# Preparing seven of eight query tiles inside the cross-attention loop, and splitting the first keys on ScalarE and VectorE

### What does this kernel compute?

```python
x = x + xattn(layernorm(x), ctx, ctx, mask)      # 32 query heads of 16, 8 key heads, t = 1601
x = x + latent_attention(layernorm(x), ...)      # 128 heads
x = x + ffn_fp8(layernorm(x), ...)               # 512 -> 1792 -> 512
# xattn: scores = einsum('bsgrd,btgd->bgrst', q, k) / 4 + mask; softmax; einsum('bgrst,btgd->bsgrd', probs, v)
```

### What was edited?

The first block keeps query tile 0 alone; the other 28 quarter tiles ("tasks", 8 heads each) are prepared in the loop, one in every second unit from unit 6 to unit 60. For each task VectorE normalises 128 x 128 numbers, ScalarE writes terms 0 to 2 and 3 to 4, GpSimd forms the rest and term 5, TensorE makes 8 transposes into the bank of `opsum` (free at that time), and ScalarE copies the bank to `q_stackT`; TensorE waits for this copy before it transposes `outT` back. The keys of batch 0 come in two halves, cast by ScalarE and subtracted by VectorE, and only slot 0 is loaded in the first block. The mean and variance of tiles 1 to 7 are taken there too, the last steps of their normalisation factor after unit 0. The loop is written as two loops, of 9 turns with tasks and 11 without.

```diff
--- before.py
+++ after.py
...
+QUARTERS = 4
+TASKS = PAIRS * QUARTERS
+TASK_LOOPS = (TASKS - QUARTERS - 1) // 3
...
-        q_stackT = sb("q_stackT", [STACK, BATCH, HEADS, SEQ], BF16)
+        q_stackT = sb("q_stackT", [STACK, TASKS, 2, 2 * REP, SEQ], BF16)
+        q_mean, q_rstd = sb("q_mean", [P, TASKS]), sb("q_rstd", [P, TASKS])
+        mv = sb("mv", [P, PAIRS, 2])
+        var, std, rstd, newt = (sb(name, [P, PAIRS]) for name in ("var", "std", "rstd", "newt"))
...
+        def load_part(sp, b, g, j, nq):
+
+            row = {3: 0, 2: 3, 1: 5}[nq] * HD
+            sp.dma_start(kslot[j][row:row + nq * HD, 0:CTX_LEN],
+                         kp[bass.ds(b, 1), bass.ds(g, 1), 0:nq].rearrange("o u q d t -> (o u q) d t"),
+                         ).then_inc(slot_loaded[j], 16)
+
+        def load_queries(sp, b, g, j):
+
+            task = b // 2 * QUARTERS + g // 2
+            if task >= QUARTERS:
+                sp.wait_ge(q_evac, task - QUARTERS + 1)
+            heads = slice(g % 2 * REP, g % 2 * REP + REP)
+            sp.dma_start(qslot[j][:].rearrange("p a (h s) -> p (a h) s", s=SEQ),
+                         q_stackT[:, task, b % 2, heads, :]).then_inc(slot_loaded[j], 16)
+
+        def load(sp, b, g, j, first):
 
             i = b * KV_HEADS + g
-            if parts_in is not None:
-                sp.wait_ge(*parts_in)
+            if b > 0:
...
+            xq = sb1("xq", [P, DM])
+            xr = sb1("xr", [P, DM])
+            q_stack = sb1("q_stack", [P, HEADS, NTERM, HD], BF16)
+            qtp = [c1.enter_context(nc.psum_tensor(f"qtp{i}", [STACK, 2 * REP, P], BF16)) for i in range(QUARTERS)]
+            x_groups = ((0, 1), (1, 4), (4, PAIRS))
+            k_halves = (slice(0, K_HALF), slice(K_HALF, CTX_LEN))
...
+                def load_tiles(group):
+                    lo, hi = x_groups[group]
+                    sp.dma_start(X[:, lo:hi], x_tiles[lo:hi].rearrange("t p d -> p t d")).then_inc(x_in[group], 16)
+
+                def store_first(q):
+
+                    if q < 2:
+                        sp.wait_ge(first_cast, 2 * q + 2)
+                    else:
+                        sp.wait_ge(first_rest, 4)
+                    sp.dma_start(kparts[0, q], kpart[q][:]).then_inc(first_stored[q], 16)
+
+                def load_rows(j, nq):
+                    sp.wait_ge(first_stored[nq - 1], 16)
+                    load_part(sp, 0, j, j, nq)
+
+                load_tiles(0)
+                for half in range(2):
+                    sp.dma_start(kfull[:, k_halves[half]], ctx_k[0][:, k_halves[half]]).then_inc(first_in[half], 16)
+                load_tiles(1)
+                load_tiles(2)
                 for half in range(2):
                     sp.dma_start(maskrow[half * SEQ:(half + 1) * SEQ, :], mask).then_inc(mask_in, 16)
-
+                for q in range(3):
+                    store_first(q)
                 for j in range(2):
                     load_v(sp, j, j, True)
-                sp.wait_ge(k_stored, 48)
+                for nq in (1, 2, 3):
+                    load_rows(0, nq)
                 sp.wait_ge(ev_act, 2)
                 sp.wait_ge(ev_dve, 2)
-                for j in range(SLOTS):
-                    load(sp, 0, j, j, True)
+                load_queries(sp, 0, 0, 0)
 
             @block.gpsimd
             def _(pool):
-                load_ctx(pool, 0)
                 nc.gpsimd.memset(ident[:], 0.0).then_inc(id_zero, 1)
...
+                pool.wait_ge(first_rest, 4)
                 load_ctx(pool, 1)
-                for t in range(LATE_THIRD, PAIRS):
-                    pool.wait_ge(q2_ready, t + 1)
-                    nc.gpsimd.tensor_tensor(q_stack[:, t % 2, :, 5, :], third_of(t), q_stack[:, t % 2, :, 3, :],
-                                            ALU.subtract).then_inc(q3_pool, 1)
-                pool.wait_ge(k_in, carrier)
 
...
+                def subtract(q, half):
+
+                    dve.wait_ge(first_cast, 2 * q + half + 1)
+                    dst = kfull if q == 0 else kpart[2]
+                    cols = k_halves[half]
+                    v.tensor_tensor(dst[:, cols], kfull[:, cols], kpart[q][:, cols],
+                                    ALU.subtract).then_inc(first_rest, 1)
+
+                def evac(q):
+                    dve.wait_ge(tr_ready, q + 1)
+                    v.tensor_copy(q_stackT[:, q].rearrange("p b h s -> p h b s"),
+                                  qtp[q][:].rearrange("p h (b s) -> p h b s", b=2)).then_inc(ev_dve, 1)
+
+                qs = xq[:].rearrange("p (h d) -> p h d", d=HD)
+                rs = xr[:].rearrange("p (h d) -> p h d", d=HD)
+                dve.wait_ge(x_in[0], 16)
+                layer_norm(nc, dve, link, X, (0, 1), bn, mv, var, std, rstd, newt, var_ready, std_ready, 1)
+                link(v.tensor_scalar(rstd[:, 0:1], rstd[:, 0:1], float(HD) ** -0.5, None, ALU.mult))
+                subtract(0, 0)
+                link(v.tensor_scalar(xq[:], X[:, 0, :], mv[:, 0, 0:1], rstd[:, 0:1], ALU.subtract, ALU.mult))
+                v.tensor_copy(q_stack[:, :, 0, :], qs).then_inc(q1_ready, 1)
+                subtract(0, 1)
+                dve.wait_ge(first_rest, 2)
+                subtract(1, 0)
+                dve.wait_ge(q1_ready, 1)
+                link(v.tensor_tensor(rs, qs, q_stack[:, :, 0, :], ALU.subtract))
+                v.tensor_copy(q_stack[:, :, 3, :], rs).then_inc(q2_ready, 1)
+                subtract(1, 1)
+                dve.wait_ge(q2_ready, 1)
+                v.tensor_tensor(q_stack[:, :, 5, :], rs, q_stack[:, :, 3, :], ALU.subtract).then_inc(q3_ready, 1)
+                stats(1)
+                for q in (1, 3):
+                    evac(q)
+                stats(2)
+                for t in range(1, PAIRS):
                     last = v.bn_aggr(mv[:, t, :], bn[:, t, :])
                 link(last)
+                v.tensor_scalar(var[:, 1:], mv[:, 1:, 1], EPS, None, ALU.add).then_inc(var_ready, 1)
...
+                def cast(q, half):
+
+                    if q == 0:
+                        act.wait_ge(first_in[half], 16)
+                    else:
+                        act.wait_ge(first_rest, half + 1)
+                    nc.scalar.copy(kpart[q][:, k_halves[half]], kfull[:, k_halves[half]]).then_inc(first_cast, 1)
+
+                def evac(q):
+                    act.wait_ge(tr_ready, q + 1)
+                    nc.scalar.copy(q_stackT[:, q].rearrange("p b h s -> p h b s"),
+                                   qtp[q][:].rearrange("p h (b s) -> p h b s", b=2)).then_inc(ev_act, 1)
+
+                nc.scalar.activation(std[:, 0:1], var[:, 0:1], ACT.Sqrt).then_inc(std_ready, 1)
+                for q in range(2):
+                    for half in range(2):
+                        cast(q, half)
+                act.wait_ge(q1_ready, 1)
+                for term in (1, 2):
+                    nc.scalar.copy(q_stack[:, :, term, :], q_stack[:, :, 0, :]).then_inc(copy_act, 1)
+                act.wait_ge(q2_ready, 1)
+                nc.scalar.copy(q_stack[:, :, 4, :], q_stack[:, :, 3, :]).then_inc(copy_act, 1)
+                for q in (0, 2):
+                    evac(q)
+                act.wait_ge(var_ready, 2)
+                nc.scalar.activation(std[:, 1:], var[:, 1:], ACT.Sqrt).then_inc(std_ready, 1)
...
+        def task_at(i):
+
+            return i // 2 + 1 if 2 * QUARTERS - 2 <= i <= 2 * TASKS - 4 and i % 2 == 0 else None
+
+        norm_h = q_norm[:].rearrange("p (h d) -> p h d", d=HD)
+        rest_h = q_rest[:].rearrange("p (h d) -> p h d", d=HD)
+
+        def repeated(x, count):
+            return x.rearrange("p h (o d) -> p h o d", o=1).to_broadcast([P, 2 * REP, count, HD])
+
+        q_ps = opsum[0:STACK, :].bitcast(BF16).rearrange("p (h n) -> p h n", n=P)
         block = c.enter_context(nc.Block())
 
...
+            def rest(n):
+                pool.wait_ge(q_first, n - QUARTERS + 1)
+                carry_wait(pool, carrier)
+                g.tensor_tensor(rest_h, norm_h, q_terms[:, :, 0, :], ALU.subtract).then_inc(q_rested, 1)
+
+            def last_term(n):
+                pool.wait_ge(q_second, n - QUARTERS + 1)
+                carry_wait(pool, carrier)
+                g.tensor_tensor(q_terms[:, :, 5, :], rest_h, q_terms[:, :, 3, :], ALU.subtract).then_inc(q_ready, 1)
+
+            def batch(b, x_tile=None, parts=True, more=True, tasks=()):
 
                 for u in range(KV_HEADS):
                     n = 2 * KV_HEADS * b + 2 * u
                     move(n, 2 * u % 4)
+                    if u in tasks and u % 2 == 1:
+                        rest(QUARTERS * b + (u + 3) // 2)
                     move(n + 1, (2 * u + 1) % 4)
+                    if u in tasks and u % 2 == 1:
+                        last_term(QUARTERS * b + (u + 3) // 2)
                     for part in ((0,), (1, 2), (3,), (4, 5))[u] if parts and u < 4 else ():
                         split(pool, carrier, b + 1, part)
```

(195 more changed lines are left out.)

96 lines of the change are left out of this document (25 added, 71 removed).

### What did one profiled run look like?

The page is one execution under the profiler, slowest core; times in us unless marked ns, Lnnn a source line. Parts: engine busy times, 40 slices in busy tenths (PEclk is TensorE's granted clock), DMA queues, the critical chain, the costliest instruction groups (busy, mean ns, idle before and its releaser), DMA issues. The chain is left out here.

```text
span 1909.5 us, 46556 instructions
## 1 busy us (share of the span) xinstructions
PE 1813.8 (95%) x16704; PEld 1155.4 (61%) x16704; DVE 1271.3 (67%) x2122; ACT 849.0 (44%) x1824; POOL 676.2 (35%) x702
## 2 busy tenths in 40 slices
PE   3799999999999999996999999999999999899998
PEld 3577767766766776774365555556565555454553
DVE  8566666666566666664377777777777775479874
ACT  5466666666666666664323233232323233241111
POOL 4677777777777777752000000000000000000000
PEclk9899999999999999998999999999999999999999
DMA  4233434443444444331412121211111110010000
GB/s 149 84 112 116 117 118 118 119 124 116 118 120 120 123 120 122 103 84 40 149 45 68 60 59 55 68 60 51 47 49 51 49 40 21 13 65 6 12 11 17
DMA packets 118316, 148.78 MB, mean 78 GB/s; under 512 B 48064, under 2 KB 80448, under 8 KB 118272
## 3 DMA queue, kind: packets, MB, share of 16 engines
q1 hardware_dynamic: 112128, 115.45, 21.0%
q0 software_dynamic: 6144, 32.79, 4.9%
HBM read 106.50 MB, written 35.40 MB: 74 GB/s over the span
## 5 line engine op out<-in xcount | busy, mean ns | idle before, releaser
L1446 DVE CUSTOM_DVE_ANT_0 shift<-scores,maskrow 128x1601 f32<-128x1601 f32 x256 | 467.7, 1827 | 316.5 <-PE scores L1345 316.5
L1490 ACT ACTIVATE probsT<-tring 128x512 f32<-128x512 f32 (+1 forms) x896 | 444.3, 571 | 152.6 <-PE tring L1366 135.8
L1258 POOL TENSOR_SCALAR shift<-shift,negmax 128x1601 f32<-128x1601 f32 x256 | 410.5, 1607 | 202.2 <-DVE negmax L1446 198.2
L508 PE MATMUL rope_ps<-xT,wslot 128*128 128x512 f32 x1024 | 467.7, 600 | 4.7 <-DMA wslot<-in_wq_rope 4.7
L1366 PE MATMUL tring<-ident,shift 128*128 128x128 f32 x3072 | 393.2, 278 | 10.9 <-POOL shift L1258 8.3
L1366 PEld LDWEIGHTS tring<-ident,shift 128*128 128x128 f32 x3072 | 334.6, 141 | 49.4 <-ACT probsT L1490 14.2
L508 PEld LDWEIGHTS rope_ps<-xT,wslot 128*128 128x128 f32 x1024 | 185.0, 190 | 204.0 <-issue 203.9
L489 POOL COPY vpair<-vnat 64x32 f32 (+1 forms) x256 | 53.0, 207 | 670.2 <-PE out_ps L544 616.9
L1345 PE MATMUL scores<-kslot,qslot 96*128 96x512 bf16 (+1 forms) x1024 | 218.7, 336 | 13.4 <-DVE negmax L1446 7.6
L688 ACT ACTIVATE aprobs<-aprobs 128x512 f32<-128x512 f32 x128 | 80.6, 630 | 258.4 <-DVE aprobs L618 258.4
L1380 PE MATMUL opsum<-probsT,vslot 128*17 128x256 f32 x3072 | 185.6, 380 | 0.6 <-issue 0.6
(11 more groups left out here) (152 smaller groups left out, 1947.6 us busy)
## 6 DMA issues: line engine op xcount, KB each, us to landing
kparts_scratch<-kpart POOLq DMA_DIRECT2D x48, 400.2 KB, 4.9
kslot<-kparts_scratch SPq DMA_DIRECT2D x128, 150.1 KB
wslot<-in_wq_rope SPq DMA_DIRECT2D x64, 256.0 KB, 2.6
vslot<-in_ctx_v SPq DMA_DIRECT2D x128, 110.5 KB, 2.2
kfull<-in_ctx_kT POOLq DMA_DIRECT2D x16, 800.5 KB, 8.3
kslot<-kparts_scratch SPq DMA_DIRECT2D x128, 100.1 KB
wdeq_scratch<-wdone SPq DMA_DIRECT2D x28, 256.0 KB, 2.0
wslots<-wdeq_scratch SPq DMA_DIRECT2D x28, 256.0 KB, 3.0
```

The lines of the kernel that those rows point to most:

```text
L508: last = nc.tensor.matmul(rope_ps[half][:], wslot[s][:, ch, :], xT[:, ch, half * 512:(half + 1) * 512], start=(ch == 0), stop=(ch == DC - 1))
L1258: g.tensor_scalar(shift[j][:, 0:CTX_LEN], shift[j][:, 0:CTX_LEN], -1.0, negmax[:, j:j + 1], ALU.mult, ALU.add).then_inc(moved, 1)
L1446: v.tensor_tensor_reduce(out=shift[j][:, 0:CTX_LEN], in0=sc_flat[:, 0:CTX_LEN], in1=maskrow[:], scale=-1.0, scalar=3.0e38, op0=ALU.add, op ...
L1490: a.activation(dst, src, ACT.Exp).then_inc(exped, 1)
```

### What were the times without the change?

| | before |
|---|---|
| time, median of 3 runs | 1911.98 us (1911.46 to 1912.22) |
| time of the profiled execution | 1911.09 us |
| its span | 1909.5 us |
| TensorE busy | 1813.8 us (95%) |
| VectorE busy | 1271.3 us (67%) |
| ScalarE busy | 849.0 us (44%) |
| GpSimd busy | 676.2 us (35%) |
| mean granted TensorE clock | 0.988 |

### What was predicted before the run?

The prediction took TensorE to bound the loop (busy 195.45 of 200 us), after a start in which it makes no score until 52.76 us. It summed 1912 - 27 + 22 = 1907 us, between 1895 and 1920.

### Faster or slower?

New time over old: 1.0027, so close to no change.

| | before | after |
|---|---|---|
| time, median of 10 runs | 1911.81 us (1910.46 to 1912.26) | 1917.17 us (1914.51 to 1918.81) |
| span of the profiled execution | 1909.5 us | 1913.0 us |
| busy TensorE / ScalarE / GpSimd | 1813.8 / 849.0 / 676.2 us | 1814.9 / 873.0 / 679.5 us |

The kernel became slower, by a ratio of 1.0027 (95% interval 1.0017 to 1.0036). TensorE's busy time hardly moved, and ScalarE's additional 24 us are not on the engine that bounds the loop: the time went into waits, so it has to be found along the timeline.

The account below looks back on a forecast made before the run.

Parts of the forecast that it names:

- the gain: Before the loop: seven of eight query tiles removed, first scores some 29 us earlier, 2 us given back; about 27 us.
- what comes back: In the loop: transposes and added waits of 28 tasks, about 14 + 8 = 22 us.
- the waits per task: In the loop, beside the transposes: waits for ScalarE's copy and GpSimd's small operations, about 8 us in all.
- the waits for the copy: In the loop: ScalarE's 1.02 us copy ahead of four exponentials, 0.2 to 0.4 us more per task, 6 to 11 us.
- GpSimd's share: In the loop: its two small operations per task cost a few tenths where it also splits keys.
- scenario for a slower kernel: Loop: waits for copy, GpSimd and VectorE behind it; 1.4 us per task, 39 us with transposes, 1924 us; slower: chance 0.22.
- the transposes: On TensorE in the loop: 28 tasks of 8, 0.49 us per task, 14 us in all.
- the last split: Before the loop: the keys, in halves on two engines, finish splitting at about 13 us instead of 20.6.
- VectorE's end: Before the loop: VectorE takes statistics of seven tiles and two evacuations, to about 21 us.
- The statistics after unit 0: Last steps of the statistics, moved after unit 0: scores wait there for VectorE, giving back about 2 us.

### Why was the prediction wrong: the loop gave back more, and the start gave less?

The prediction had the trade (time saved ahead of the loop against work and waits added in it) and the sign of both terms, but both sizes were off by about 5 us, and it called faster by 5 us what became slower by 5.36 us. It put the gain at 27 us and what comes back at 22; the runs showed 22.4 and 27.8.

**Main cause.** The 28 query tasks inside the loop cost 27.8 us (1917.17 us against 1889.35 us with all their work taken out), while the earlier start gives 22.4 us, by ScalarE's first copy of `outT`, ahead of the first task (59.36 us instead of 81.71). The difference, 5.4 us, is the slowdown. The cost has three parts. The loop runs in pairs of units, and there is one task for every pair; by the length of the 29 pairs around the 28 tasks, taking out one part after the other, they are 7.9 us for VectorE's normalisation held by GpSimd (397.98 us with it, 390.06 with it on ScalarE), 8.9 us for ScalarE's copy from PSUM, which delays exponentials TensorE waits for (390.06 to 381.18), and 10.1 us for the eight transposes and the rest (381.18 to 371.12). They add up to 26.9 us; the 0.9 us to the 27.8 of the medians is within the spread of the runs. The waits in the trace of the changed kernel agree: from 60 to 430 us TensorE waited 6.8 us in 6 places for exponentials behind a held normalisation, and 9.9 us in 26 places for those behind the copy. The parts depend on the order: with the copy shortened first, 397.98 us fell only to 396.59, and nine normalisations instead of six were then held.

**The step that failed in the loop: the waits per task, without VectorE held by GpSimd.** The prediction put the waits for the copy at 0.2 to 0.4 us per task, which was right (0.38 us in the undisturbed pair, 8.9 us in all), and GpSimd's share at "a few tenths" where keys are split. It said 22 us come back; 27.8 did, or 26.5 by the traces between ScalarE's 1st and 30th copy of `outT`. Its sum left out a wait that it named only in its scenario for a slower kernel, VectorE behind GpSimd, and which cost 7.9 us. That wait was real: six normalisations of 0.34 us took 2.74 to 3.52 us and made pairs of 14.3 to 14.9 us instead of 13.0 to 13.6. The trace of the kernel before already had the sign of it. A tensor_tensor of 128 x 8 numbers took 3.83 us instead of 0.17, and ended as GpSimd's key split did:

```profile
16.86 3.83 DVE L1147 TENSOR_TENSOR rstd<-rstd,newt 128x8 f32<-128x8 f32 x1
...
17.30 3.36 POOL L1008 TENSOR_TENSOR kpart<-kfull,kpart 128x800 bf16<-128x800 f32 x2
```

The scenario for a slower kernel put all waits at 1.4 us per task with the transposes, 39 us; the runs showed 1.0 us (27.8 us for 28 tasks), between that and the 0.8 us of the forecast. Taking this wait away was enough to turn the sign: with the normalisation on ScalarE the kernel took 1908.95 us, 0.9989 of the kernel before (0.9979 to 0.9998), and with a reduction of single elements in VectorE's same place 1908.39 us, 0.999 (0.998 to 0.9999). The start has an equal share in the miss: had it given the forecast 27 us, the same loop would have taken about 1912.5 us, as long as before the change (an estimate, 1917.17 - 4.6).

**The transposes: somewhat too dear.** 32 had taken 1.96 us, so 0.49 us per task and 14 us in all were forecast. In the loop eight took 0.43 us of TensorE, 28 of them 12 us. With the normalisation on ScalarE and the copy short, only 10.1 us were left above the kernel without task work, and about 2.7 of these are TensorE's additional waits for GpSimd (5.8 us against 3.1), so the transposes cost less than they take. No run isolates them.

**The step that failed ahead of the loop: the gain of the start, over-estimated by 5 us.** First scores were forecast at 22 to 24 us and came at 28.81. The engines' work was timed well, with the last split at 12.2 us (forecast 13) and VectorE's end at 20.4 (forecast 21). But the path then went through three stores of 400 KB and three loads, which were given no time of their own. The stores took 10.6 us to land, against 3.3 before, while the DMA share of the stretch from 10 to 20 us was 1.04, against 0.66. After them the last load, of the query rows, was issued at 23.47 us and landed at 28.8, when the DMA share was only 0.28, so full DMA engines do not explain this part. That the loads not yet needed (800 KB of the next batch's keys, 1.8 MB of `x`, the mask) slow the stores fits these numbers but is not shown: with the 800 KB issued later the stores still took 9.0 us, and its first scores at 26.71 us lie near the 26.86 of a kernel without that edit. Another cause was not tried: the change also moved the stores from GpSimd's queue to SyncE's, behind the loads of `x` and of the mask. In the kernel before, the first store, issued at 10.77 us, landed in 5.8 us, although the DMA share from 10 to 12 us was 1.07. What makes the stores slow stays open.

**The statistics after unit 0: half the forecast.** 2 us were forecast for finishing the normalisation factor there. The lead fell by 1.6 us, from 23.95 at the first scores to 22.35 at ScalarE's first copy of `outT`, but only about 1 us of it is the statistics: from the third scores to the fourth it took 5.90 us instead of 4.85. The first scores themselves took 1.51 us instead of 0.85, which is 0.7 us. Two of the small operations of the statistics were held as well, for 1.46 and 1.45 us instead of 0.17, and ended as two operations of GpSimd did.

**What ended where it was.** After the last task the pairs are as long as before the change (12.6 and 13.4 us). They lose another 0.77 us over 34 pairs, mostly as 0.08 us in every third one. It is not the tasks, since the kernel without any task work loses 0.78 us there too; the cause was not tried.

### What carries over to other kernels?

Work moved from a prologue, in which the bound engine waits, into a loop that keeps it 98% busy costs up to its full time on that engine, plus the waits that it makes for it; compare that sum with the time the prologue's critical path really loses, stores and loads included. Before VectorE work goes into a loop in which GpSimd is busy, choose a form that GpSimd does not hold, or give it to ScalarE: here that was worth 8 us of 1917. And a wait taken away can come back elsewhere: the small copy alone brought 1.2 us, which is less than the spread of the runs, and 10.5 us once the normalisation was off VectorE.

### What did the runs show of the hardware?

- A VectorE tensor_scalar of 128 x 128 fp32 numbers took 0.34 us where nothing held it and up to 3.97 us beside GpSimd, while a tensor_reduce of the same numbers took 0.28 us all 28 times. The Trainium skill, page "SBUF — State Buffer", section "Who interferes with whom", says that the two engines contend for one pair of ports by an exclusive lock, that tensor_scalar can take it and tensor_reduce never does on trn2. The traces agree.
- The hold can outlast one GpSimd instruction: from 268.63 us it spanned the rest of two operations on `shift` and a cast of 1.51 us. In other tasks the wait was over with the first (0.57 us). In the three cases of 3.5 us the normalisation had even started before the first of the two operations, at 339.18 us against 339.41, while GpSimd was issuing a transfer (338.77 to 339.36). What decides between the two was not tried.
- In the loop of the changed kernel VectorE's 64 reciprocals and 64 reductions of `osum` kept their 0.18 and 0.43 to 0.44 us throughout.
